# Forming the next head's weight product between the score steps of the current head, in an attention block between two expert FFNs

### Which function is being tuned?

```python
def _L0_attn_ref(x, Wkqv, bkqv, Wp, bp):        # H = 16 heads, D = 1024, DH = 64
    y = jnp.einsum('bnd,hde->bhne', x, Wkqv) + bkqv[None, :, None, :]
    k = y[..., :Dm]; q = y[..., Dm:2 * Dm]; v = y[..., 2 * Dm:]
    A = jnp.einsum('bhnd,bhmd->bhnm', q, k) / jnp.sqrt(jnp.float32(Dm))
    A = jnp.where(mask[None, None], A, -jnp.inf)   # causal
    A = jax.nn.softmax(A, axis=-1)
    sa = jnp.einsum('bhnm,bhmd->bnhd', A, v).reshape(Bm, Nm, Dm)
    return sa @ Wp + bp

def _L0_ffn_ref(x, controller, f1, bias, f2):    # groups of 32 tokens, one token per expert
    ...
x = x + 0.5 * _L0_ffn_ref(_layernorm(x), controller, f1, bias, f2)
x = x + _L0_attn_ref(_layernorm(x), Wkqv, bkqv, Wp, bp)
x = x + 0.5 * _L0_ffn_ref(_layernorm(x), controller, f1, bias, f2)
```

### What was edited?

The ring of PSUM banks, and with it every engine's order, is rearranged. M of head 0 is formed at the start as before. M of every later head is formed during the scores of the head before it: two of its banks behind each odd score step, copied by VectorE behind that step's maxima. The leftovers of a head (turnings, values, turned outputs) go between the Q' banks of the next. The reductions of both the query and the key blocks now stand on VectorE at the start of a head, behind the leftover outputs. In the issue order the head's weights move behind the natural blocks. Of the two chunk copies of an odd step the first, of 1024 columns, moves from ScalarE to VectorE. In the first FFN two weight loads are issued later.

```diff
@@ -54,17 +54,20 @@
         first[kind, i] = len(uses)
         uses.extend((kind, i, j) for j in range(n))
 
+    for n in range(16):
+        add("M", n, 1)
     for h in range(H):
-        for ib in range(8):
-            add("M", 8 * h + ib, 2)
-            if h > 0 and h % 2 == 0 and ib == 7:
+        for n in range(32):
+            add("Q", 32 * h + n, 1)
+            if h > 0 and h % 2 == 0 and n == 16:
                 add("A", h // 2 - 1, 2)
-        add("Q", h, 32)
         if h % 2 == 0:
             add("V", h // 2, 16)
         for p in range(16):
-            k = 16 * h + p
-            add("S", k, banks_of(ORDER[p]))
+            add("S", 16 * h + p, banks_of(ORDER[p]))
+            if p % 2 == 1 and h + 1 < H:
+                add("M", 16 * (h + 1) + p - 1, 1)
+                add("M", 16 * (h + 1) + p, 1)
     add("A", H // 2 - 1, 2)
     return uses, first
...
@@ -468,28 +472,30 @@
                     load_f1(0)
                 if n in (1, 3):
                     load_f2(0, n // 2)
-                if n == 6:
+                if n == (12 if f == 0 else 6):
                     load_f1(1)
-                if n == 10:
-                    if f == 1:
-
-                        e.wait_ge(p_av, NSTEP)
-                        e.wait_ge(p_sa, H)
-                        e.wait_ge(v_nat, 16 * H)
-                    load_f2(1 if f == 0 else 2, 0)
-                    load_f2(1 if f == 0 else 2, 1)
+                if f == 1 and n == 10:
+
+                    e.wait_ge(p_av, NSTEP)
+                    e.wait_ge(p_sa, H)
+                    e.wait_ge(v_nat, 16 * H)
+                    load_f2(2, 0)
+                    load_f2(2, 1)
 
             e.wait_ge(p_lg, 4 * (f + 1))
             e.memset(inner[:], 0.0).then_inc(g_z, 1)
             if f == 1:
 
                 e.wait_ge(p_pj, 16)
-            load_f2(2 if f == 0 else 1, 0)
-            load_f2(2 if f == 0 else 1, 1)
+            load_f2(1, 0)
+            load_f2(1, 1)
 
             e.wait_ge(p_t, 32 * (f + 1))
             e.wait_ge(g_ca, 16 * (f + 1))
             load_f1(2)
+            if f == 0:
+                load_f2(2, 0)
+                load_f2(2, 1)
             load_f2(3, 0)
             e.wait_ge(p_f1, 16 * f + 12)
             load_f1(3)
...
@@ -573,7 +579,6 @@
                 natural(1024, h)
             value_weights(0)
             for h in range(1, H):
-                head_weights(e, h)
                 e.wait_ge(v_nat, nn)
                 e.dma_start(bq_row[:], bkqv[h, 1024:2048].partition_broadcast(128)
                             ).then_inc(s_bq, 16)
@@ -583,6 +588,7 @@
                 if h + 1 < H:
                     key_row(h + 1)
                     natural(1024, h + 1)
+                head_weights(e, h)
             ffn_pool(e, 1)
...
@@ -807,7 +813,8 @@
             def values(k):
 
                 c0 = 64 * ((k // 16) % 2)
-                e.wait_ge(a_tp, TURNED[k + 2])
+                e.wait_ge(a_tp, k + 2)
+                e.wait_ge(v_tp, k // 2 + 1)
                 if k > 0:
 
                     e.wait_ge(v_o, k)
@@ -824,9 +831,11 @@
 
                 first_, n = chunks_of(k)[x]
                 e.wait_ge(a_ex, piece_of(k, first_ + n - 1))
-                if k + x > 0:
-
-                    e.wait_ge(a_tp, TURNED[k] + x)
+
+                if x == 1:
+                    e.wait_ge(v_tp, k // 2 + 1)
+                elif k > 0:
+                    e.wait_ge(a_tp, k)
                 o = 1024
                 for i2 in range(n):
...
@@ -846,37 +855,44 @@
 
             e.wait_ge(v_cb, 32)
             e.wait_ge(a_lt, 16)
+            def weights_product(h, n):
+
+                ib, jh = n // 2, n % 2
+                b = take(FIRST["M", 16 * h + n])
+                for c in range(8):
+                    i = e.matmul(bank(b),
+                                 wq_sb[:, 1024 * c + 128 * ib: 1024 * c + 128 * (ib + 1)],
+                                 wk_sb[:, 1024 * c + 512 * jh: 1024 * c + 512 * (jh + 1)],
+                                 start=(c == 0), stop=(c == 7))
+                i.then_inc(p_m, 1)
+
+            e.wait_ge(s_wqk, 64)
+            for n in range(16):
+                weights_product(0, n)
             for h in range(H):
-                e.wait_ge(s_wqk, 32 * (h + 2))
-                for ib in range(8):
-                    for jh in range(2):
-                        b = take(FIRST["M", 8 * h + ib] + jh)
-                        for c in range(8):
-                            i = e.matmul(bank(b),
-                                         wq_sb[:, 1024 * c + 128 * ib: 1024 * c + 128 * (ib + 1)],
-                                         wk_sb[:, 1024 * c + 512 * jh: 1024 * c + 512 * (jh + 1)],
-                                         start=(c == 0), stop=(c == 7))
-                        i.then_inc(p_m, 1)
-                    if h > 0 and ib < 2:
-                        for x in range(len(chunks_of(16 * h - 2 + ib))):
-                            turn(16 * h - 2 + ib, x)
-                    if h > 0 and ib == 1:
+                if h > 0:
+                    turn(16 * h - 2, 0)
+                for n in range(32):
+                    ts, jb = n // 8, n % 8
+                    if ts == 0:
+                        e.wait_ge(v_m, 16 * h + (15 if jb < 4 else 16))
+                    b = take(FIRST["Q", 32 * h + n])
+                    for c in range(8):
+                        i = e.matmul(bank(b),
+                                     M_sb[:, 1024 * c + 128 * jb: 1024 * c + 128 * (jb + 1)],
+                                     ln2_fm[:, 2048 * c + 512 * ts: 2048 * c + 512 * (ts + 1)],
+                                     start=(c == 0), stop=(c == 7))
+                    i.then_inc(p_q, 1)
+
+                    if h > 0 and n == 3:
+                        turn(16 * h - 1, 0)
+                        turn(16 * h - 1, 1)
+                    if h > 0 and n == 5:
                         values(16 * h - 4)
-                    if h > 0 and ib == 4:
+                    if h > 0 and n == 9:
                         values(16 * h - 2)
-                    if h > 0 and h % 2 == 0 and ib == 7:
+                    if h > 0 and h % 2 == 0 and n == 16:
                         turn_outputs(h // 2 - 1)
-                for ts in range(4):
-                    for jb in range(8):
-                        if ts == 0:
-                            e.wait_ge(v_m, 16 * h + (15 if jb < 4 else 16))
-                        b = take(FIRST["Q", h] + 8 * ts + jb)
-                        for c in range(8):
-                            i = e.matmul(bank(b),
-                                         M_sb[:, 1024 * c + 128 * jb: 1024 * c + 128 * (jb + 1)],
-                                         ln2_fm[:, 2048 * c + 512 * ts: 2048 * c + 512 * (ts + 1)],
-                                         start=(c == 0), stop=(c == 7))
-                        i.then_inc(p_q, 1)
                 if h == 0:
...
@@ -918,6 +934,11 @@
                         if p >= 2:
                             for x in turned_behind(k, i2):
                                 turn(k - 2, x)
+                    if p % 2 == 1 and h + 1 < H:
+                        if p == 1:
+                            e.wait_ge(s_wqk, 32 * (h + 3))
+                        weights_product(h + 1, p - 1)
+                        weights_product(h + 1, p)
             for k in range(NSTEP - 2, NSTEP):
                 for x in range(len(chunks_of(k))):
...
@@ -1152,33 +1173,45 @@
                     e.tensor_scalar_mul(stg[:, c0: c0 + 64], psO[:, 64 * j: 64 * (j + 1)],
                                         lsum[:, 8 + m + j: 9 + m + j]).then_inc(v_o, 1)
 
+            def turned(k):
+
+                if k >= 4:
+                    e.wait_ge(p_av, k - 3)
+                e.wait_ge(p_tp, TURNED[k] + 1)
+                e.tensor_copy(PT_sb[k % 4][:, 0: 1024], psT[:, 1024: 2048]).then_inc(v_tp, 1)
+
+            def weights_copied(h, n):
+                ib, jh = n // 2, n % 2
+                e.wait_ge(p_m, 16 * h + n + 1)
+                e.tensor_copy(M_sb[:, 1024 * ib + 512 * jh: 1024 * ib + 512 * (jh + 1)],
+                              bank(FIRST["M", 16 * h + n] % 6)).then_inc(v_m, 1)
+
+            for n in range(16):
+                weights_copied(0, n)
+                if n % 2 == 1:
+                    query_bias(0, [n // 2])
+            w = vstep(e.memset(ones[:], 1.0))
+            e.wait_ge(s_row, 48)
+            e.wait_ge(v_own, w)
+            e.scalar_tensor_tensor(bqT_sb[:], bqT_sb[:], 1.0 / 32.0, bkT_sb[:],
+                                   ALU.mult, ALU.mult).then_inc(v_c, 1)
+            key_bias(0)
+            key_bias(1)
             for h in range(H):
-                for ib in range(8):
-                    for jh in range(2):
-                        n = 2 * ib + jh
-                        e.wait_ge(p_m, 16 * h + n + 1)
```

(47 more changed lines are left out.)

### What did one profiled run look like?

One profiled execution on the slowest core, in us unless ns is written; L12 is line 12 of the kernel. 1 busy time (PEld: TensorE's weight loads), 2 busy tenths in 40 slices (PEclk: granted clock), 3 DMA queues, 4 the chain that ended last, 5 costly groups with the idle time before them and its releaser, 6 DMA issues.

```text
span 3325.8 us, 59238 instructions; the slowest of 8 cores (3297.0 to 3325.8 us)
## 1 busy us (share of the span) xinstructions
PE 3083.5 (93%) x21456; PEld 1648.2 (50%) x21456; DVE 1562.5 (47%) x3741; ACT 1285.9 (39%) x2265; POOL 342.5 (10%) x473
## 2 busy tenths in 40 slices
PE   5886799999999999999999999999999999988886
PEld 3552354455444545454545454545454545454562
DVE  3667535253525353535344434444343435244675
ACT  2554233433343334343434343434342434241461
POOL 3103310010101010101010101010101010003201
PEclk8788899999999999999999999999999999999999
DMA  9526762534244333424251526151706070407616
GB/s 200 77 39 166 165 105 33 83 46 73 42 73 60 59 53 62 73 47 67 48 84 35 79 37 95 24 91 25 112 7 108 8 118 2 65 29 205 114 29 214
DMA packets 125224, 253.87 MB, mean 76 GB/s; under 512 B 16528, under 2 KB 35600, under 8 KB 124944
## 3 DMA queue, kind: packets, MB, share of 16 engines
q0 software_dynamic: 109616, 205.55, 38.4%
q1 hardware_dynamic: 15328, 44.54, 3.8%
HBM read 396.85 MB, written 25.17 MB: 127 GB/s over the span
## 4 chain that ended last, share of the span: by engine, by line
PE 86%; DVE 4%; issue 3%; ACT 3%; DMA 2%; POOL 0%; SPq 0%; DVEq 0%; ACTq 0%; POOLq 0%
PE psF L909 27%; PE psF L875 27%; PE psF L855 13%; PE psT L832 4%; PE psF L717 4%; PE psO L817 2%; PE psO L631 2%; PE psF L691 2%; PE psF L893 2%; ACT PT_sb L1340 2%; DMA xc<-x 1%; PE psF L658 1%; DVE X L1090 1%; PE psF L605 1%; PE psF L764 1%
## 5 line engine op out<-in xcount | busy, mean ns | idle before, releaser
L909 PE MATMUL psF<-ln_fm,Q_sb 128*128 128x512 bf16 (+3 forms) x5120 | 1003.7, 347 | 19.5 <-ACT P_sb L1381 18.5
L875 PE MATMUL psF<-ln_fm,M_sb 128*128 128x512 bf16 x4096 | 886.7, 379 | 0.0
L909 PEld LDWEIGHTS psF<-ln_fm,Q_sb 128*128 128x128 bf16 x5120 | 464.8, 98 | 432.3 <-issue 36.0
L875 PEld LDWEIGHTS psF<-ln_fm,M_sb 128*128 128x128 bf16 x4096 | 400.5, 98 | 481.6
L1363 ACT ACTIVATE Q_sb<-psF,u_sb 128x512 bf16<-128x512 f32 x512 | 351.7, 687 | 733.8 <-PE psF L875 514.7
L1206 DVE TENSOR_REDUCE mxv<-psF 128x1 f32<-128x512 f32 (+2 forms) x234 | 237.6, 1030 | 657.4 <-PE psF L909 656.8
L1381 ACT ACTIVATE P_sb<-psF,nmx 128x1024 bf16<-128x1024 f32 (+7 forms) x384 | 329.8, 862 | 367.2 <-DVE nmx L1221 312.5
L855 PE MATMUL psF<-wk_sb,wq_sb 128*128 128x512 bf16 x2048 | 452.8, 380 | 1.4 <-ACT ln_fm L1256 1.4
L1340 ACT ACTIVATE PT_sb<-psT 128x1024 bf16<-128x1024 bf16 (+7 forms) x384 | 297.1, 774 | 362.6 <-PE psT L832 362.6
L552 POOL DMA_DIRECT2D nat<-wkqv x256 | 136.2, 542 | 1984.5 <-DVE nat L1122 1982.4
L855 PEld LDWEIGHTS psF<-wk_sb,wq_sb 128*128 128x128 bf16 x2048 | 197.2, 98 | 234.1 <-issue 4.9
(11 more groups left out here) (107 smaller groups left out, 2113.9 us busy)
## 6 DMA issues: line engine op xcount, KB each, us to landing
nat<-wkqv POOLq DMA_DIRECT2D x256, 256.0 KB, 7.4
wq_sb<-wqT POOLq DMA_DIRECT2D x15, 2048.0 KB, 20.3
wk_sb<-wkT POOLq DMA_DIRECT2D x15, 2048.0 KB, 32.0
X<-f POOLq DMA_DIRECT2D x12, 1024.0 KB, 16.5
X<-f POOLq DMA_DIRECT2D x4, 2048.0 KB, 23.7
f1x<-f POOLq DMA_DIRECT2D x4, 2048.0 KB, 23.3
bq_row<-bkqv POOLq DMA_DIRECT2D x16, 512.0 KB, 26.0
bk_row<-bkqv POOLq DMA_DIRECT2D x16, 512.0 KB, 6.1
```

Of the source, the lines that this page charges most:

```text
L875: i = e.matmul(bank(b), M_sb[:, 1024 * c + 128 * jb: 1024 * c + 128 * (jb + 1)], ln2_fm[:, 2048 * c + 512 * ts: 2048 * c + 512 * (ts + 1)] ...
L909: i = e.matmul(bank(b, kw), Q_sb[:, 2048 * c + 128 * qb: 2048 * c + 128 * (qb + 1)], ln2_fm[:, 2048 * c + 512 * i2: 2048 * c + 512 * i2 + kw],
```

### How long did it take before?

| what | value |
|---|---|
| median of 3 runs | 3327.37 us |
| profiled execution | 3327.51 us, span of its slowest core 3325.8 us |
| spans of the 8 cores | 3297.0 to 3325.8 us, mean granted TensorE clock 0.971 to 0.983 |
| TensorE matmul busy | 3083.5 us (93%) |
| VectorE, ScalarE, GpSimd busy | 1562.5 (47%), 1285.9 (39%), 342.5 us (10%) |
| Q' products (L875) | 886.7 us in 4096 matmuls |
| scores (L909) | 1003.7 us in 5120 |
| weight products M (L855) | 452.8 us in 2048 |
| turning the probabilities (L832) | 184.4 us in 2176 |
| V products (L893), 560 to 2960 us | 53.6 us in 896 |
| one odd head at its start, by the timeline | M 1189 to 1220, Q' 1220 to 1276, scores 1276 to 1349 us |

### What was predicted before the run?

The prediction took TensorE as nearly full through the attention stage, with late head weights making it wait: 177 us lost, 57 returned by interleaving, 120 net, so 3447 us, range 3385 to 3500.

### What happened to the run time?

The edit cost 3.3% of the run time.

The change made the kernel slower: 3437.09 us median against 3327.55 us, ratio 1.0326 (95% interval 1.0308 to 1.0344). The forecast was 3447 us, range 3385 to 3500. The profiled execution's slowest core has a span of 3442.2 us. The medians in this document count every execution, while the ratios and intervals leave out those in a slower state of the chip, without which the medians are 3435 us here and 3294, 3373 and 3435 us in the three experiments.

A forecast was written before the change was run, and what follows sets the result against it.

The forecast's parts named there:

- The count to the landing in an odd head: From the start of Q': weights issued 14.5 us after the key row, landed at 81 us, wanted by TensorE at 68.
- the key row: Load of the key row, sent only after the eighth query block is done, at 34 us from the start of Q'.
- The sum of the waits: Attention stage: 40 us in head 0, 7 x 15 in odd heads, 7 x 4.5 in even heads, 177 us lost.
- The time to landing: Key-weight transfer in the attention stage: 32.0 us to landing, after 0.9 us for the second issue.
- the 2 us added in each odd head for the value weights ahead in the queue: Odd heads: the value-weight load ahead in the queue lengthens TensorE's wait from 13 us to about 15.
- the weights at 117 us against 77: Head 0: two further key rounds of 23 us on VectorE put the weights near 117 us against 77, 40 us lost.
- The 57 us credited to better interleaving: Attention stage: TensorE's waits of 38.9 us for probability copies and 17.6 us for exponentials all vanish.
- The clock: TensorE's clock falling in the stalls would add to the loss; no size given.
- The strongest way to the other side: Blocks stream faster, weights land by 68 us in every head, nothing is lost: 3272 us; chance of faster 0.09.

### Why was the prediction right, and which of its terms were off?

**The main cause.** The change made the kernel 3.3% slower because the next head's weights, which it wants at the second score step, are issued only behind sixteen natural-layout blocks that VectorE starts to reduce 20 us into Q'. In an odd head they landed 80 us after the start of Q' where TensorE stood ready at 68. In the profile TensorE waited 92.6 us for them over eleven heads, and in head 0 another 28.2 us for V additions that stood behind the same blocks on VectorE. With the issue moved to 26 us after the start of Q' and the reductions spread, and the rest of the change kept, the kernel took 3296.62 us, ratio 0.987 to the kernel before, with no such wait. With the issue then put back to 48 us, and VectorE's work left spread, it took 3374.72 us, ratio 1.010; with the issue early and the sixteen reductions left in one block, 3434.53 us, ratio 1.028. Each of these ratios is to the kernel before on the same chip. So the late issue and the block of reductions both count: with only the reductions spread the ratio falls from 1.033 to 1.010, with only the issue moved hardly at all, with both to 0.987.

**The count to the landing in an odd head: right for the first heads.** The prediction put the key row at 34 us after the start of Q', the weight issue at 48.5 and the landing at 81, by durations of single steps in the trace before. Measured in head 1 were 33.8, 47.7 and 79.5 us, and TensorE stood ready at 68.2 where 68 was said. Later the issue drifted back, to 52.1 us in head 13, and the time to landing shrank, from 30.9 to 24.5 us.

**The sum of the waits: right in kind, too large by nearly half.** The prediction had 177 us lost: 40 in head 0, 15 in each odd head, 4.5 in each even one. Measured were 33.9 in head 0 (28.2 + 5.7), 74.4 in the seven odd heads (8.5 to 13.6 each), and 12.6 in the even heads (4.0, 4.1 and 4.4 in heads 2, 4 and 6, none behind them): 121 us. Two terms were mis-sized. The time to landing was taken as 32.0 us for every head; it was 30 to 32 us up to head 5 and 24 to 25 us in heads 11 and 13. And the 2 us added in each odd head for the value weights ahead in the queue, 14 in all, cannot be seen in the waits: in head 1 the weights landed 79.5 us after the start of Q', in head 2, without value weights ahead, 80.4. In head 0 the prediction had the weights at 117 us against 77; they landed at 111, and it did not name the wait in which most of this was spent: 28.2 of the 33.9 us were a wait on VectorE's additions to V, not on weights.

**The 57 us credited to better interleaving: little more than half of it came.** The prediction took it that every wait on probability copies and exponentials would vanish. With the weights early, the stretch from the first M product to the last score matmul took 2576.3 us in place of 2609.6, so 33 us came back in the profile, 25 of them as less idle time of TensorE (62.3 us before, 36.9 after); the other 8 are not traced. The timed medians differ by 41.5 us (3338.13 to 3296.62). 23.1 us of waiting on the chunk copy remained: the two chunks of an odd step go through the same half of a PSUM bank pair, and the second must wait for the copy of the first, whichever engine makes it.

**The clock: named, not counted.** The prediction said that a falling clock would add to the loss and gave it no number. Behind ten of the waits on weights the two product banks took 5.1 to 6.4 us, 58.7 together, against 35.2 for the same pairs in the kernel with early weights: 23.5 us more, and 1.7 us more behind the eleventh. Behind the 28.2 us wait of head 0 the remaining 80 value matmuls took 7.1 us, where by the rate of the kernel before (128 in 7.5 us) they take 4.7: 2.4 us more. The clock there (the last three figures of the row are clock, DMA share and GB/s):

```profile
498.00:502.00 4.00, 3.99 (x38) 4.00 (x39) 2.47 (x17) 0.00 (x0) 2.53 (x5) 0.50 1.09 162
```

Together that is 28 us. The Trainium skill, in "TensorE: Matmul & The Clock Gate", section "HAM oscillation — how this bites in real kernels", describes a loop in which each wait for a transfer makes the next tile start at half clock; by that rule each of these waits pays once more behind its end, and the trace agrees: the granted clock was 1.00 before the wait from 680.7 us, 0.50 in it, and 1.00 again only from 698 us. Behind the shorter wait, of 4.0 us, that ended at 863.9 us the product started at 1.00 and the clock fell under it, to 0.58 over the next 4 us: the cost behind the wait is there too, the start at half clock is not.

**The sum that the runs give.** 121 for the waits, 28 for the clock and 2 for a first product stage of head 0 of 32.0 us against 30.0 make 151 us of loss; less 33 returned, 118 us, beside 118.3 measured in the attention stage of the slowest core and 109.5 between the medians. So the forecast of 3447 us came close to 3437.09 partly by luck: the waits were overestimated by 56 us, and against that stand a return overestimated by 24 and the clock, left out, with 28.

**The strongest way to the other side** was that the blocks stream faster and the weights land by 68 us. They streamed as in the trace before (7.7 us to landing in the median against 7.4). The time it gave, 3272 us (its own terms give 3271), would also not have come without the waits, since only part of the credit was real.

### What carries over to other kernels?

When a product is moved earlier, follow its operand's load back through the issuing engine's program order, with each step's start taken from whatever frees the buffer ahead of it: here a matmul that needs no extra time became late because its load stood behind sixteen buffers paced by VectorE. A transfer queue and the engine that empties its buffers share a budget: moving the weights ahead of the blocks without moving the reductions turned 121 us of waiting, 93 of it on the transfer, into 111 us, all of it behind VectorE. Add the half clock behind each wait, and do not credit waits that come from one buffer used twice in a row.

### What did the runs show of the hardware that was not expected?

The landing of the key weights, 2048 KB behind the query weights of the same size, fell within one execution of the changed kernel. The chain of waits that ended last (start us, us, what) shows it in heads 0, 2, 7 and 13:

```profile
488.66 32.19 DMA wk_sb<-wkT
...
831.26 32.42 DMA wk_sb<-wkT
...
1691.23 27.38 DMA wk_sb<-wkT
...
2696.46 24.54 DMA wk_sb<-wkT
```

In the kernel with early weights the median was 32.0 us, as before, and its cores' spans lay within 5.3 us of each other (3287.1 to 3292.4 us); in the changed kernel they spread over 75.6 us (3366.6 to 3442.2), with a median of 27.3 us. The Trainium skill, in "HBM Reference", section "Specifications (TRN2)", says that the two cores of a domain share its bandwidth and that one streaming alone gets more than its share; by that, cores that have drifted apart load faster, which would fit these two kernels. The spread does not order all of them, though: the kernel before had spans 28.8 us apart and a median of 32.0 us, and the kernel with the reductions spread and the weights issued 48 us into Q' had spans 29.0 us apart and 26.1 us. No run varied the spread by itself, and the position of the weights among the other transfers differs too, so what shortened the landings stays open. A forecast that takes one median for all heads does not see it.
